# Seven small routing operations of a mixture-of-experts layer on GpSimd in place of VectorE, in a fused recurrent language-model tower

## The chip, the cores and the metric

The kernel runs on one core of one Trainium2 chip. The metric is the device time of one execution in microseconds (us). The core has five engines that run their own instruction streams and meet at semaphores: TensorE (PE, with its weight loads PEld), VectorE (DVE), ScalarE (ACT), GpSimd (POOL) and SyncE (SP).

## What is computed

The input is 8 sequences of 256 token numbers. Three layers follow one another, with 64 features between them:

```python
# 1. token layer: nine rows of the table around each id, one linear map
gathered = emb[clip(x[..., None] + offsets)]              # 9 rows of 64
h = einsum('btkh,ohk->bto', gathered, W) + b
# 2. two recurrent layers of 256 units over the 256 time steps, then a map back to 64
pre = inp @ W_ih.T + (b_ih + b_hh);  h_t = tanh(pre_t + h_{t-1} @ W_hh.T)
h = h + (rnn_1(rnn_0(layernorm(h))) @ fc_w.T + fc_b)
# 3. eight experts, the best two of each token
n = layernorm(h)
probs = softmax(n @ router_w.T);  rw, re = top_k(probs, 2);  rw = rw / rw.sum()
combine = zeros(N, 8).at[arange(N), re].set(rw)
h = h + n + sum_e combine[:, e] * (gelu(n @ w1[e] + b1[e]) @ w2[e] + b2[e])
```

With two experts chosen, the two normalised weights depend only on the difference g of the two largest logits: they are 0.5 + 0.5 tanh(g/2) and 0.5 + 0.5 tanh(-g/2).

## The kernel before, in words

Time is cut into 16 tiles of 16 steps; a tile has 128 rows (16 steps by 8 sequences), one on each partition. The work is written as periods. In period i the first recurrent layer (layer 0) does the 16 steps of tile i; the second (layer 1) follows five steps behind; part `a` gathers and prepares tile i+1; `f1` ends the recurrence of tile i-1 and normalises it; `f2` routes tile i-2 through the experts. The table's rows for tile i+2 are fetched by an indirect DMA that GpSimd issues. Periods -1, 0, 1, 2 and 14, 15, 16, 17 are written out, periods 3 to 13 are a hardware loop. Period 16 has no layer 0, and period 17 has `f2` alone, for the last tile.

The order on each engine is written by hand. One step of a layer is a circle: TensorE adds the recurrent product (`recurrent`, matmuls on L465), VectorE transposes the result from PSUM (`turn`, L347, the tile z), ScalarE takes the tanh (L268, the tile hid), and TensorE goes on with it. Two such circles run, one for each layer. In each step s every engine does layer 0's part, then `filler(i, has, s, 0)`, then layer 1's part, then `filler(i, has, s, 1)`. All other work of the period sits in these fillers, at places (s, b); TensorE numbers them w = 2s + b.

The routing chain of a tile, before:
- TensorE computes the logits at w = 2; VectorE takes the eight largest (L387) at (2, 1) and their places (L391) at (3, 0).
- VectorE computes the two differences `gap` (L395, L396) at (3, 1); the places as float `top_f` (L402) at (4, 0).
- ScalarE takes the tanh `rw` (L300) at (4, 0); VectorE makes `share` = 0.5 rw + 0.5 (L405) at (4, 1).
- VectorE makes `c1` and `c2` (L409, L411) at (5, 0) and (5, 1): for each expert, share if its number is the chosen one, else 0.
- VectorE adds them to `comb` (L415) at (6, 0) and splits off two remainders (L418 at (6, 1), L421 at (7, 1)), so that three bf16 parts carry the fp32 weight.
- TensorE transposes `comb` at w = 19 (L580), ScalarE copies it (L308), TensorE spreads it over the partitions, VectorE multiplies the experts' activations by it (L427).

VectorE reads `h2_ps` from PSUM bank `bank_f` in L370 at (7, 0); the transpose at w = 19 writes into the same bank. Since VectorE works in order, the semaphore `comb_done` of L421 at (7, 1) also told TensorE that L370 was over.

GpSimd, before, does in each period, in this order: `gather` (copy of 128 row numbers L219, a drain, the indirect DMA L221; waits `win_t`, the transposes of the tile before, w = 11); the two operations of `f1` (L234, L236, wait `st2`, VectorE's L376); three of `a` (L241, L243, L245); and `hx` (L250, waits `xn2_done` and `o_done` of the tile before). It has no routing work. A helper `waits_apart` puts a wait that is always met ahead of the real one, so that the two are instructions of their own; `reach` leaves out waits for zero. Waits inside the loop compare with a register, worked out on the engine's queue (L165).

Of the kernel before, what the change touches and what calls it, by code (L numbers as in the profile page):

```python
# [8 lines left out]
ALU = mybir.AluOpType  # L9
# [24 lines left out]
def hi(ap):  # L34

    return ap.bitcast(BF16)[..., 1::2]


def build(nc, ids, table, conv_w, conv_b, wih0, whh0, bias0, wih1, whh1, bias1_rows, one_rows,
          fc_w, fc_b, router, w1, b1, w2, b2, ident, sel, expert_no, out):  # L40
    out_v = out.rearrange("b t d -> t b d")
    with ExitStack() as ctx:
# [50 lines left out]
        top = sb("top", [TOK, 8])  # L93
        top_i = sb("top_i", [TOK, 8], U32)
        top_f = sb("top_f", [TOK, 2])
        gap = sb("gap", [TOK, 2])
        rw = sb("rw", [TOK, 2])
        share = sb("share", [TOK, 2])
        c1 = sb("c1", [TOK, EXPERTS])
        c2 = sb("c2", [TOK, EXPERTS])  # L100
        comb = sb("comb", [TOK, COMB // EXPERTS, EXPERTS])
# [59 lines left out]
        def reach(eng, semaphore, value):  # L161

            if isinstance(value, int) and value <= 0:
                return
            eng.wait_ge(semaphore, value)  # L165

        def waits_apart(eng, *waits):


            waits = [(semaphore, v if isinstance(v, int) else eng.to_reg(v)) for semaphore, v in waits]  # L170
            eng.wait_ge(init_done, 8)
            for semaphore, value in waits:
                reach(eng, semaphore, value)
# [33 lines left out]
        @block.gpsimd  # L207
        def _(pool):
            nc.gpsimd.memset(half_neg[:], -0.5).then_inc(init_done, 1)
            nc.gpsimd.memset(xn[:, D:D + 2], 1.0).then_inc(init_done, 1)  # L210
            nc.gpsimd.memset(xn2[:, D:D + 1], 1.0).then_inc(init_done, 1)
            pool.wait_ge(init_done, 8)
            pool.wait_ge(starts_ready, 1)

            def gather(t):

                reach(pool, win_t, t)
                reach(pool, gathered, 16 * t)
                nc.gpsimd.tensor_copy(row_now[:], start_row[:, bass.ds(t, 1)])  # L219
                pool.drain()  # L220
                pool.indirect_dma_start(out=window[:, :], out_offset=None, in_=table,  # L221
                                        in_offset=bass.IndirectOffsetOnAxis(ap=row_now[:, 0:1], axis=0)
                                        ).then_inc(gathered, 16)

            gather(0)
            pool.wait_ge(ld_misc, 16)

            def body(i, has):
                if has["gather"]:
                    gather(i + 2)  # L230
                if has["f1"]:
                    t = i - 1
                    waits_apart(pool, (st2, t + 1))
                    nc.gpsimd.tensor_scalar(ve2[:], mv2[:, 1:2], EPS, None, ALU.add).then_inc(var2, 1)  # L234
                    pool.wait_ge(var2, t + 1)
                    nc.gpsimd.tensor_tensor(rs2[:], ve2[:], half_neg[:], ALU.pow).then_inc(rs2_done, 1)  # L236
                if has["a"]:
                    t = i + 1

                    pool.wait_ge(h_sb, t + 1)  # L240
                    nc.gpsimd.tensor_tensor(h_all[:, bass.ds(t * D, D)], h_now[:], fc_bias[:], ALU.add).then_inc(h_saved, 1)  # L241
                    waits_apart(pool, (st1, t + 1))
                    nc.gpsimd.tensor_scalar(ve1[:], mv1[:, 1:2], EPS, None, ALU.add).then_inc(var1, 1)  # L243
                    pool.wait_ge(var1, t + 1)
                    nc.gpsimd.tensor_tensor(rs1[:], ve1[:], half_neg[:], ALU.pow).then_inc(rs1_done, 1)  # L245
                if has["f1"]:
                    t = i - 1
                    pool.wait_ge(xn2_done, t + 1)
                    reach(pool, o_done, t)
                    nc.gpsimd.tensor_tensor(hx[:], h2[:], xn2[:, 0:D], ALU.add).then_inc(hx_done, 1)  # L250

            periods(pool, body)


        @block.scalar
        def _(ac):
# [14 lines left out]
            def filler(i, has, s, b):  # L271
                at = (s, b)
                if has["a"]:
                    t = i + 1
                    if at == (6, 0):
                        ac.wait_ge(win_t, t + 1)
                        nc.scalar.copy(winT[0:64, 4, :], win4_ps).then_inc(win_sb, 1)  # L277
                    if at == (6, 1):
                        nc.scalar.copy(winT[:, 0:2, :], winT_ps[:, 0:2, :]).then_inc(win_sb, 1)
                    if at == (7, 0):  # L280
                        nc.scalar.copy(winT[:, 2:4, :], winT_ps[:, 2:4, :]).then_inc(win_sb, 1)
                    if at == (9, 1):
                        ac.wait_ge(conv_done, t + 1)
                        reach(ac, h_saved, t)
                        reach(ac, xn_done, t)
                        nc.scalar.copy(h_now[:], h_ps).then_inc(h_sb, 1)
                    if at == (14, 0):
                        ac.wait_ge(xT_t, t + 1)
                        nc.scalar.copy(xT[:], xT_ps).then_inc(xT_sb, 1)
                if has["f1"]:  # L290
                    t = i - 1
                    if at == (14, 1):
                        ac.wait_ge(x2T_t, t + 1)
                        nc.scalar.copy(x2T[:], x2T_ps).then_inc(x2T_sb, 1)
                if has["f2"]:
                    t = i - 2
                    if at == (4, 0):
                        ac.wait_ge(gap_done, t + 1)
                        reach(ac, share_done, t)
                        nc.scalar.activation(rw[:], gap[:], ACT.Tanh, scale=0.5).then_inc(rw_done, 1)  # L300
                    if at in ((4, 1), (5, 0), (5, 1), (7, 1)):
                        g = ((4, 1), (5, 0), (5, 1), (7, 1)).index(at)
                        if g == 0:
                            ac.wait_ge(u_done, t + 1)
                        nc.scalar.activation(act[:, g, :], u_ps[:, g, :], ACT.Gelu).then_inc(act_done, 1)  # L305
                    if at == (10, 0):
                        ac.wait_ge(combT_t, t + 1)
                        nc.scalar.copy(combT[:], combT_ps).then_inc(combT_sb, 1)  # L308
# [14 lines left out]
        def _(dve):  # L323
# [25 lines left out]
            def filler(i, has, s, b):  # L349
# [32 lines left out]
                if has["f2"]:  # L382
# [5 lines left out]
                    if at == (3, 0):  # L388

                        waits_apart(dve, (top_done, t + 1))  # L390
                        nc.vector.max_index(top_i[:], top[:], logit_ps).then_inc(index_done, 1)  # L391
                    if at == (3, 1):
                        dve.wait_ge(index_done, t + 1)
                        reach(dve, rw_done, t)
                        nc.vector.tensor_tensor(gap[:, 0:1], top[:, 0:1], top[:, 1:2], ALU.subtract)  # L395
                        nc.vector.tensor_tensor(gap[:, 1:2], top[:, 1:2], top[:, 0:1], ALU.subtract).then_inc(gap_done, 1)  # L396

                    if at == (4, 0):
                        nc.vector.tensor_copy(top_f[:], top_i[:, 0:2]).then_inc(topi_done, 1)  # L402
                    if at == (4, 1):
                        dve.wait_ge(rw_done, t + 1)
                        nc.vector.tensor_scalar(share[:], rw[:], 0.5, 0.5, ALU.mult, ALU.add).then_inc(share_done, 1)  # L405
                    if at == (5, 0):
                        dve.wait_ge(share_done, t + 1)
                        dve.wait_ge(topi_done, t + 1)
                        nc.vector.tensor_scalar(c1[:], eno_sb[:], top_f[:, 0:1], share[:, 0:1], ALU.is_equal, ALU.mult)  # L409
                    if at == (5, 1):  # L410
                        nc.vector.tensor_scalar(c2[:], eno_sb[:], top_f[:, 1:2], share[:, 1:2], ALU.is_equal, ALU.mult).then_inc(c12, 1)  # L411
                    if at == (6, 0):
                        dve.wait_ge(c12, t + 1)
                        reach(dve, combT_t, t)
                        nc.vector.tensor_tensor(comb[:, 0, :], c1[:], c2[:], ALU.add).then_inc(comb_hi, 1)  # L415
                    if at == (6, 1):
                        dve.wait_ge(comb_hi, t + 1)
                        nc.vector.tensor_tensor(comb[:, 1, :], comb[:, 0, :], hi(comb[:, 0, :]), ALU.subtract).then_inc(comb_rest, 1)  # L418
                    if at == (7, 1):
                        dve.wait_ge(comb_rest, t + 1)  # L420
                        nc.vector.tensor_tensor(comb[:, 2, :], comb[:, 1, :], hi(comb[:, 1, :]), ALU.subtract).then_inc(comb_done, 1)  # L421
                    if at in ((11, 1), (12, 0), (13, 0), (13, 1)):

                        g = ((11, 1), (12, 0), (13, 0), (13, 1)).index(at)
# [25 lines left out]
        def _(pe):  # L450
# [58 lines left out]
            def filler(i, has, s, b):  # L509
# [53 lines left out]
                if has["f2"]:  # L563
# [7 lines left out]
                    if w in (4, 5, 6, 8):  # L571
# [4 lines left out]
                        if g == PAIRS - 1:  # L576
                            last.then_inc(u_done, 1)
                    if w == 19:
                        pe.wait_ge(comb_done, t + 1)
                        turn(combT_ps, comb[:].rearrange("p c e -> p (c e)")).then_inc(combT_t, 1)  # L580
                    if w == 22:
# [72 lines left out]
```

## Time and profile before

| | us |
|---|---|
| median of 3 runs | 341.59 (340.61 to 343.08) |
| the profiled execution: its time | 340.75 |
| the profiled execution: span from first to last instruction | 338.6 |
| busy: PE / DVE / ACT / POOL | 286.7 / 177.5 / 144.7 / 56.6 |
| one period of the loop (149.85 to 167.22) | 17.37 |

All times in the rows are from the profiled execution, in us from the start of its span; the time of that execution is 2.15 us more than the span. An operation on a timeline has its start, its duration, its engine and line, the names out<-in, and in brackets the idle time of the engine ahead of it with what ended it. In the list of groups, "busy" is the sum and "mean ns" is one instruction. The idle time of an engine that is off the path costs nothing.

### The profile page before, as it was taken

Reading aid. Unit: us, or ns where it says so; the run is one execution under the profiler, and the core shown is the slowest. Engines: PE = TensorE matmul, PEld = TensorE weight load, DVE = VectorE, ACT = ScalarE, POOL = GpSimd, SP = SyncE. Lnnn points to the kernel's source line nnn. Section 1 sums busy time; section 2 is a strip of 40 time slices with the busy share of each in tenths; the row PEclk is TensorE's granted clock in tenths of the full one; section 3 lists DMA queues with packets and bytes.
Section 4 is the critical chain, followed back from the end, with each engine's and each line's share of the span. In section 5 each row is a group of like instructions: output and inputs, shape, how many; then the busy total and the mean of one; then the engine's idle time right before and its main releaser. Section 6 shows DMA issues by size and latency. Waiting matters only on the chain.

```text
span 338.6 us, 29003 instructions
## 1 busy us (share of the span) xinstructions
PE 286.7 (85%) x12848; PEld 221.3 (65%) x12848; DVE 177.5 (52%) x904; ACT 144.7 (43%) x706; POOL 56.6 (17%) x135
## 2 busy tenths in 40 slices
PE   5487877777869999999999999999999987777765
PEld 5365656565647777777777777777777766555543
DVE  1124444443545666565756565656566654444443
ACT  1124443423535545455545454546464544334321
POOL 2201030210211303030303030303030300200000
PEclk9569999979999999999999999999999999999965
DMA  7301010100100101010101010101010100000000
GB/s 211 69 2 41 5 40 6 39 4 8 43 5 4 35 4 35 4 35 4 35 4 35 4 35 4 35 4 35 4 35 4 35 6 4 7 8 4 10 2 11
DMA packets 7132, 7.68 MB, mean 23 GB/s; under 512 B 4836, under 2 KB 5926, under 8 KB 7087
## 3 DMA queue, kind: packets, MB, share of 16 engines
q0 software_dynamic: 1280, 4.72, 4.9%
q1 hardware_dynamic: 4780, 2.04, 2.5%
q8 instruction: 38, 0.62, 0.8%
q10 hardware_dynamic: 1026, 0.25, 0.3%
q14 instruction: 8, 0.06, 0.1%
HBM read 6.48 MB, written 0.52 MB: 21 GB/s over the span
## 4 chain that ended last, share of the span: by engine, by line
PE 67%; issue 11%; DVE 11%; ACT 8%; DMA 2%; POOL 1%; POOLq 0%; DVEq 0%
PE pre L465 50%; DVE z L347 9%; ACT hid L268 8%; PE bank_u L472 6%; PE bank_t L477 4%; PE bank_f L477 2%; PE bank_a L477 2%; DMA window<-in_table,row_now 2%; PE bank_a L472 1%; PE bank_f L505 1%; PE bank_t L472 1%; DMA ids_sb<-in_ids 0%; DVE actc L427 0%; POOL window L221 0%; PE bank_f L472 0%
## 5 line engine op out<-in xcount | busy, mean ns | idle before, releaser
L465 PE MATMUL pre<-whh,hid 128*32 128x64 f32 (+3 forms) x8192 | 217.7, 224 | 30.3 <-issue 12.8
L347 DVE STREAM_TRANSPOSE z<-pre 128x64 f32<-128x64 f32 x512 | 127.8, 250 | 140.6 <-PE pre L465 126.1
L465 PEld LDWEIGHTS pre<-whh,hid 128*32 128x32 f32 (+3 forms) x8192 | 138.7, 100 | 81.2 <-ACT hid L268 46.2
L268 ACT ACTIVATE hid<-z 128x16 f32<-128x16 f32 x512 | 110.5, 216 | 170.5 <-DVE z L347 161.9
L465 PE MATMUL pre<-wih_sb,hid 128*32 128x64 f32 x1024 | 40.0, 222 | 1.9 <-issue 1.9
L472 PE MATMUL bank_u<-x2T,w_sb 65*32 65x128 f32 x512 | 26.2, 282 | 1.2 <-issue 0.9
L465 PEld LDWEIGHTS pre<-wih_sb,hid 128*32 128x32 f32 x1024 | 25.3, 112 | 2.4 <-issue 2.2
L465 PE MATMUL pre<-wih_sb,xT 66*32 66x64 f32 x512 | 22.4, 223 | 2.0 <-issue 1.7
L472 PE MATMUL bank_a<-conv_sb,winT 128*32 128x64 f32 (+1 forms) x640 | 21.6, 227 | 0.3 <-ACT winT L277 0.3
L465 PE MATMUL pre<-bias,ones 128*32 128x64 f32 x512 | 21.5, 221 | 0.4 <-issue 0.4
L219 POOL COPY row_now<-start_row 128x1 uint32 (+1 forms) x16 | 2.9, 183 | 113.2 <-PE bank_a L477 111.1
L472 PE MATMUL bank_u<-w_sb,actc 128*32 128x64 f32 x512 | 19.6, 235 | 1.3 <-DVE actc L427 1.0
L221 POOL DMA_INDIRECT window<-in_table,row_now x16 | 17.6, 1098 | 14.3 <-issue 14.3
L427 DVE TENSOR_TENSOR actc<-act,bank_t 128x128 f32<-128x128 f32 x64 | 17.2, 276 | 1.6 <-PE bank_t L472 1.6
L250 POOL TENSOR_TENSOR hx<-h,xn 128x64 f32<-128x64 f32 x16 | 5.1, 321 | 75.2 <-DVE o_sb L432 75.2
L477 PE MATMUL bank_t<-id_sb,window 128*128 128x128 f32 x64 | 14.5, 311 | 2.8 <-DMA window<-in_table,row_now 2.5
L305 ACT ACTIVATE act<-bank_u 128x128 f32<-128x128 f32 x64 | 16.1, 262 | 0.9 <-PE bank_u L472 0.9
L465 PEld LDWEIGHTS pre<-wih_sb,xT 66*32 66x32 f32 x512 | 14.6, 112 | 2.8 <-issue 2.1
L472 PEld LDWEIGHTS bank_u<-w_sb,actc 128*32 128x32 f32 x512 | 11.9, 115 | 4.4 <-DVE actc L427 4.1
L472 PEld LDWEIGHTS bank_a<-conv_sb,winT 128*32 128x32 f32 (+1 forms) x640 | 14.0, 113 | 0.9 <-ACT winT L277 0.8
L465 PEld LDWEIGHTS pre<-bias,ones 128*32 128x32 f32 x512 | 14.2, 111 | 0.7 <-issue 0.7
L472 PEld LDWEIGHTS bank_u<-x2T,w_sb 65*32 65x32 f32 x512 | 13.0, 114 | 1.5 <-issue 1.1
(68 smaller groups left out, 219.1 us busy)
## 6 DMA issues: line engine op xcount, KB each, us to landing
whh<-in_whh SPq DMA_DIRECT2D x2, 256.0 KB, 3.4
out<-o_sb SPq DMA_DIRECT2D x16, 32.0 KB, 1.8
wih_sb<-in_wih SPq DMA_DIRECT2D x1, 256.0 KB, 3.4
window<-in_table,row_now POOLq DMA_INDIRECT x16, 3.7
w_sb<-in_w SPq DMA_DIRECT2D x2, 128.0 KB
sel_f<-in_sel SPq DMA_DIRECT2D x1, 144.0 KB
conv_sb<-in_conv_w ACTq DMA_DIRECT2D x1, 128.0 KB
bias<-in_bias_rows SPq DMA_DIRECT2D x1, 128.0 KB, 3.9
```

Source lines behind the costliest of these rows:

```text
L219: nc.gpsimd.tensor_copy(row_now[:], start_row[:, bass.ds(t, 1)])
L221: pool.indirect_dma_start(out=window[:, :], out_offset=None, in_=table, in_offset=bass.IndirectOffsetOnAxis(ap=row_now[:, 0:1], axis=0)).t ...
L250: nc.gpsimd.tensor_tensor(hx[:], h2[:], xn2[:, 0:D], ALU.add).then_inc(hx_done, 1)
L268: nc.scalar.activation(hid[l][:, :, BATCH * (slot + 1):BATCH * (slot + 2)], z[l][:, :, BATCH * q:BATCH * (q + 1)], ACT.Tanh).then_inc(stat ...
L305: nc.scalar.activation(act[:, g, :], u_ps[:, g, :], ACT.Gelu).then_inc(act_done, 1)
L347: nc.vector.transpose(z[l][:], pre[l][slot // SUB % 2][:, 0:D].rearrange("p (c x) -> p c x", c=KT)).then_inc(turned[l], 1)
L427: nc.vector.tensor_tensor(actc[:, g, :], act[:, g, :], cb_ps[:, g, :], ALU.mult).then_inc(actc_done, 1)
L465: last = mm(dst[32 * j:32 * j + left.shape[-1], 0:D], left, right[:, j * D:(j + 1) * D], start=start, stop=stop, skip_group_check=True)
L472: last = mm(dst[c:c + 32], left[:, c:c + 32], right, start=start, stop=stop, skip_group_check=True)
L477: return nc.tensor.transpose(dst, left, id_sb[:])
L505: last = mm(h2_ps[j * ROWS:(j + 1) * ROWS], hid[1][:, k, BATCH + j * ROWS:BATCH + (j + 1) * ROWS], fc_sb[:, k, :], start=(k == 0), stop=(k ...
```

## The change

The seven operations `gap` (two), `top_f`, `share` and `comb` (three) leave VectorE's fillers and stand as one block at the head of GpSimd's period, before `gather`. VectorE keeps the maxima, the index search, `c1` and `c2`. Both `gap` operations now raise `gap_done`, so ScalarE waits for 2t + 2. TensorE's transpose at w = 19 gets a wait on `h2_done` of its own, in front of the one on `comb_done`.

```diff
             def body(i, has):                                  # GpSimd
+                if has["f2"]:
+                    t = i - 2
+                    pool.wait_ge(index_done, t + 1)
+                    reach(pool, rw_done, t)
+                    nc.gpsimd.tensor_tensor(gap[:, 0:1], top[:, 0:1], top[:, 1:2], ALU.subtract).then_inc(gap_done, 1)
+                    nc.gpsimd.tensor_tensor(gap[:, 1:2], top[:, 1:2], top[:, 0:1], ALU.subtract).then_inc(gap_done, 1)
+                    nc.gpsimd.tensor_copy(top_f[:], top_i[:, 0:2]).then_inc(topi_done, 1)
+                    waits_apart(pool, (rw_done, t + 1))
+                    nc.gpsimd.tensor_scalar(share[:], rw[:], 0.5, 0.5, ALU.mult, ALU.add).then_inc(share_done, 1)
+                    pool.wait_ge(c12, t + 1)
+                    reach(pool, combT_t, t)
+                    nc.gpsimd.tensor_tensor(comb[:, 0, :], c1[:], c2[:], ALU.add).then_inc(comb_hi, 1)
+                    pool.wait_ge(comb_hi, t + 1)
+                    nc.gpsimd.tensor_tensor(comb[:, 1, :], comb[:, 0, :], hi(comb[:, 0, :]), ALU.subtract).then_inc(comb_rest, 1)
+                    pool.wait_ge(comb_rest, t + 1)
+                    nc.gpsimd.tensor_tensor(comb[:, 2, :], comb[:, 1, :], hi(comb[:, 1, :]), ALU.subtract).then_inc(comb_done, 1)
                 if has["gather"]:
                     gather(i + 2)
...
                     if at == (4, 0):                           # ScalarE
-                        ac.wait_ge(gap_done, t + 1)
+                        ac.wait_ge(gap_done, 2 * t + 2)
...
-                    if at == (3, 1):                           # VectorE
-                        dve.wait_ge(index_done, t + 1)
-                        reach(dve, rw_done, t)
-                        nc.vector.tensor_tensor(gap[:, 0:1], ...)
-                        nc.vector.tensor_tensor(gap[:, 1:2], ...).then_inc(gap_done, 1)
-                    if at == (4, 0):
-                        nc.vector.tensor_copy(top_f[:], ...).then_inc(topi_done, 1)
-                    if at == (4, 1):
-                        dve.wait_ge(rw_done, t + 1)
-                        nc.vector.tensor_scalar(share[:], ...).then_inc(share_done, 1)
...
-                    if at == (6, 0):
-                        dve.wait_ge(c12, t + 1)
-                        reach(dve, combT_t, t)
-                        nc.vector.tensor_tensor(comb[:, 0, :], ...).then_inc(comb_hi, 1)
-                    if at == (6, 1):
-                        dve.wait_ge(comb_hi, t + 1)
-                        nc.vector.tensor_tensor(comb[:, 1, :], ...).then_inc(comb_rest, 1)
-                    if at == (7, 1):
-                        dve.wait_ge(comb_rest, t + 1)
-                        nc.vector.tensor_tensor(comb[:, 2, :], ...).then_inc(comb_done, 1)
...
                     if w == 19:                                # TensorE
+                        pe.wait_ge(h2_done, t + 2 if has["f1"] else t + 1)
                         pe.wait_ge(comb_done, t + 1)
```

## Rows read from the trace of the kernel before

**Rows 1.** The page, chain of work that ended last: by engine, by line

```profile
PE 67%; issue 11%; DVE 11%; ACT 8%; DMA 2%; POOL 1%; POOLq 0%; DVEq 0%
```

**Rows 2.** Chain in order of time (start, us, what), one period

```profile
158.66 0.26 DVE z L347
...
161.98 0.26 DVE z L347
```

**Rows 3.** Timeline of VectorE in the same period

```profile
157.60 0.16 DVE L391 FIND_INDEX8 top_i<-top,bank_f 128x8 uint32<-128x8 f32 x1
...
158.83 0.13 DVE L402 CAST top_f<-top_i 128x2 f32<-128x2 uint32 x1
159.10 0.25 DVE L347 STREAM_TRANSPOSE z<-pre 128x64 f32<-128x64 f32 x1
...
159.87 0.25 DVE L409 TENSOR_SCALAR c<-eno_sb,top_f,share 128x8 f32<-128x8 f32 x1
160.14 0.25 DVE L347 STREAM_TRANSPOSE z<-pre 128x64 f32<-128x64 f32 x1
160.31 0.25 DVE L411 TENSOR_SCALAR c<-eno_sb,top_f,share 128x8 f32<-128x8 f32 x1
```

**Rows 4.** Timeline of TensorE: products ahead of those transposes, and two other transposes

```profile
158.63 0.41 PE L465 MATMUL pre<-whh,hid 128*32 128x64 f32 x16
...
159.66 0.41 PE L465 MATMUL pre<-whh,hid 128*8 128x64 f32 x16
...
164.45 0.30 PE L477 MATMUL bank_f<-id_sb,comb 128*72 128x128 f32 x1
...
175.07 0.55 PE L477 MATMUL bank_t<-id_sb,window 128*128 128x128 f32 x3
```

**Rows 5.** Groups of VectorE by form: largest and smallest of the seven

```profile
L405 DVE TENSOR_SCALAR share<-rw 128x2 f32<-128x2 f32 x16 | 2.6, 163 | 0.2 <-ACT rw L300 0.2
...
L395 DVE TENSOR_TENSOR gap<-top 128x1 f32<-128x1 f32 x16 | 1.9, 120 | 0.2 <-DVE top_i L391 0.2
```

**Rows 6.** Timeline of ScalarE

```profile
159.10 0.20 ACT L300 ACTIVATE rw<-gap 128x2 f32<-128x2 f32 x1
...
165.01 0.21 ACT L286 COPY h_now<-bank_a 128x64 f32<-128x64 f32 x1
```

**Rows 7.** Timeline of GpSimd

```profile
161.77 1.10 POOL L221 DMA_INDIRECT window<-in_table,row_now  x1 [0.90 <-issue]
163.49 0.23 POOL L234 TENSOR_SCALAR ve<-mv 128x1 f32<-128x1 f32 x1 [0.62 <-DVE mv L376]
163.80 0.57 POOL L236 TENSOR_TENSOR rs<-ve,half_neg 128x1 f32<-128x1 f32 x1
165.41 0.32 POOL L241 TENSOR_TENSOR h_all<-h_now,fc_bias 128x64 f32 x1 [1.03 <-ACT h_now L286]
```

**Rows 8.** Groups of GpSimd by form: the copy of the row numbers

```profile
L219 POOL COPY row_now<-start_row 128x1 uint32 x11 | 2.0, 183 | 72.0 <-PE bank_a L477 72.0
```

**Rows 9.** Timeline of VectorE in the last two periods

```profile
326.61 0.18 DVE L376 BATCH_NORM_AGGREGATE mv<-stats 128x2 f32<-128x6 f32 x1
327.86 0.32 DVE L381 TENSOR_SCALAR xn<-h,mv,rs 128x64 f32<-128x64 f32 x1 [1.07 <-POOL rs L236]
...
330.72 0.17 DVE L391 FIND_INDEX8 top_i<-top,bank_f 128x8 uint32<-128x8 f32 x1
...
331.83 0.29 DVE L409 TENSOR_SCALAR c<-eno_sb,top_f,share 128x8 f32<-128x8 f32 x1
332.03 0.28 DVE L411 TENSOR_SCALAR c<-eno_sb,top_f,share 128x8 f32<-128x8 f32 x1
```

**Rows 10.** The same stretch: GpSimd's answer, and TensorE's transpose of comb

```profile
326.95 0.22 POOL L234 TENSOR_SCALAR ve<-mv 128x1 f32<-128x1 f32 x1 [7.26 <-DVE mv L376]
...
332.98 0.43 PE L477 MATMUL bank_f<-id_sb,comb 128*72 128x128 f32 x1 [0.56 <-DVE comb L421]
```

**Rows 11.** One line's instructions on TensorE's queue: register arithmetic

```profile
L165 PEldq ALU_OP  x242: 32/32/42, 77.8 to 273.8; - x121
```

More of the change, by code:

```diff
@@ L391, in filler @@
                         nc.vector.max_index(top_i[:], top[:], logit_ps).then_inc(index_done, 1)
-                    if at == (3, 1):
-                        dve.wait_ge(index_done, t + 1)
-                        reach(dve, rw_done, t)
-                        nc.vector.tensor_tensor(gap[:, 0:1], top[:, 0:1], top[:, 1:2], ALU.subtract)
-                        nc.vector.tensor_tensor(gap[:, 1:2], top[:, 1:2], top[:, 0:1], ALU.subtract).then_inc(gap_done, 1)
-                    if at == (4, 0):
-                        nc.vector.tensor_copy(top_f[:], top_i[:, 0:2]).then_inc(topi_done, 1)
-                    if at == (4, 1):
-                        dve.wait_ge(rw_done, t + 1)
-                        nc.vector.tensor_scalar(share[:], rw[:], 0.5, 0.5, ALU.mult, ALU.add).then_inc(share_done, 1)
                     if at == (5, 0):
@@ L411, in filler @@
                         nc.vector.tensor_scalar(c2[:], eno_sb[:], top_f[:, 1:2], share[:, 1:2], ALU.is_equal, ALU.mult).then_inc(c12, 1)
-                    if at == (6, 0):
-                        dve.wait_ge(c12, t + 1)
-                        reach(dve, combT_t, t)
-                        nc.vector.tensor_tensor(comb[:, 0, :], c1[:], c2[:], ALU.add).then_inc(comb_hi, 1)
-                    if at == (6, 1):
-                        dve.wait_ge(comb_hi, t + 1)
-                        nc.vector.tensor_tensor(comb[:, 1, :], comb[:, 0, :], hi(comb[:, 0, :]), ALU.subtract).then_inc(comb_rest, 1)
-                    if at == (7, 1):
-                        dve.wait_ge(comb_rest, t + 1)
-                        nc.vector.tensor_tensor(comb[:, 2, :], comb[:, 1, :], hi(comb[:, 1, :]), ALU.subtract).then_inc(comb_done, 1)
                     if at in ((11, 1), (12, 0), (13, 0), (13, 1)):
```

## The prediction
> **What bounds the kernel now.** I read the chain that ended last first. TensorE has 67% of it, VectorE and ScalarE together 19%, and GpSimd 1% [rows 1]. So GpSimd is free for more work, and VectorE is on the path only where it is one station of the circle product, transpose, tanh. Then I read the same chain in order of time through one period, because the shares say nothing of where the seven operations stand. They come behind the index search of 157.60 [rows 3] and ahead of TensorE's transpose of 164.45 [rows 4]. While they run the chain goes through VectorE only twice, at 158.66 and 161.98, each time for a transpose of the circle [rows 2]. None of the seven is in the chain in this period.
>
> Third, VectorE's own order: does a routing operation hold up the transpose behind it? The transpose at 159.10 has the cast of L402 (158.83 to 158.96) ahead of it [rows 3], but the product that it reads ends at 158.63 + 0.41 = 159.04 [rows 4], so it started 0.06 us behind the product, with the cast long over. The one at 160.14 stands 0.07 us behind the product that ends at 160.07, although `c1` ended at 160.12. So the delay behind the product is the same whatever filler stands between. The reader should see that VectorE's fillers lie in idle time.
>
> **What leaves VectorE.** Seven operations a tile, 120 to 163 ns each [rows 5], about 1 us a tile and some 15.6 us over 16 tiles. If all of it were on the path, 15.6 us would be won. By the 0.06 and 0.07 us above, the transposes behind them wait for TensorE, so in the fourteen periods that have both layers and `f2` (2 to 15) I take 0. The bounds are 0 and a gain of 0.1 us a period, 1.4 us in all (0.1 being more than the whole delay of a transpose behind its product). What is late next is TensorE itself, which this does not touch.
>
> **What GpSimd does in a steady period.** I work out its times from the index search, which ends at 157.76 in that period [rows 3]. GpSimd answers VectorE 0.16 us later (L376 ends at 326.79, L234 starts at 326.95) [rows 9, 10]. A tiny GpSimd operation lies between the copy's 183 ns [rows 8] and the 128x64 `h_all` with 0.32 us [rows 7]; the nearest row in kind and size is L234 with 0.23 us [rows 7]. An operation that waits for the one ahead starts 0.08 us behind it (163.72 to 163.80) [rows 7]. Both gaps are then done at 157.92 + 0.46 = 158.38. ScalarE takes them at 159.10 behind a tanh of its own [rows 6], so there is 0.7 us of cover, and `rw` stays where it was. It ends at 159.30. GpSimd answers ScalarE 0.19 us later (165.22 to 165.41) [rows 6, 7]; `share` then runs from 159.49 to 159.72, and VectorE sees it 0.03 us later (in the last periods L234 starts at 326.95 [rows 10], L236 with the steady period's distance 0.31 and duration 0.57 [rows 7] ends at 327.83, and L381 starts at 327.86 [rows 9]). `c1` started at 159.87 [rows 3]. That is the tightest place of the change: a slack of 0.12 us. I take 0 here and keep the other end for a rival.
>
> `comb` needs `c2`, which ends at 160.56 [rows 3]: 160.72 with the answer, three operations of 0.23 and two handovers of 0.08, done at 161.57. It is read at 164.45 [rows 4], so nearly 3 us of cover, and 0 on the path.
>
> **What is queued behind on GpSimd.** The gather now starts behind `comb`, at about 161.65. Its DMA instruction started at 161.77 with 0.90 us of issue ahead of it, and its copy of 0.18 ahead of that, so at 160.69 [rows 7, 8]. It is some 1.0 us later: the DMA instruction at 162.75 to 163.85 in place of 161.77 to 162.87. The rows of the table were used at 175.07 [rows 4]; with 3.7 us from issue to landing, the median of the gather's issues, they are there before 168. Cover 7 us, cost 0. L234 then starts at about 163.95 in place of 163.49, and L236 ends at 164.8 in place of 164.37; `h_all` still waits for ScalarE's copy, which ends at 165.22, so from there on GpSimd is where it was [rows 6, 7]. The normalisation that reads L236 is at (11, 0), three places behind the transpose of 164.45 at w = 19; it is covered, too. SyncE's queue is not touched.
>
> **The wait added on TensorE.** `h2_done` is raised by the filler at (7, 0) and asked for at (9, 1), over four turns later, at 164.45 [rows 4], so it is never waited for. It costs at most what the queue needs: 32 ns of register arithmetic [rows 11] and a semaphore instruction, some 0.05 us in each of fourteen periods, 0.7 us. At least it is 0, where TensorE's queue runs ahead of the array. Behind it stand the transpose of `comb` and the next step's product. I take 0.02 us a period, 0.3 us in all.
>
> **The end of the program, where nothing covers the routing.** In period 17 the chain is the routing itself. Before: the index search ends at 330.89, the transpose of `comb` starts at 332.98 [rows 9, 10], 2.09 us. After, step by step: answer 0.16, two gaps 0.46 (331.51), ScalarE 0.03 and its 0.20 for `rw` (331.74), answer 0.19, `share` 0.23 (332.16), answer 0.03: `c1` at 332.19 in place of 331.83. `c1` and `c2` as before end 0.48 us later (332.67). Answer 0.16, three operations and two handovers 0.85 (333.68), TensorE 0.06: 333.74 in place of 332.98, which is +0.76 us. With 0.18 us an operation and handovers of 0.03 it is +0.3, with 0.32 an operation +1.3; both ends are kept. In period 16 L421 stood ahead of L376, which starts at 326.61 [rows 9]; without it L376 and all behind it may start earlier, by half of an operation of 0.15 us at most (two that follow overlap), and I take -0.07.
>
> On 128x8, VectorE's own operations took 0.28 and 0.29 us in this stretch with two scalars to read [rows 9], and GpSimd's L234 on 128x1 0.22 [rows 10], so the rows show no clear loss by engine. The Trainium skill, in GPSIMD Engine Reference, section Engine selection, says that elementwise work belongs on VectorE, and that GpSimd is about two times slower with two inputs. By that rule the six operations of the chain at the end would cost twice what VectorE took, some 0.3 us each, and the last period would lose 1.3 us in place of 0.76, for a time of about 343.1 us; in the steady period the rule speaks against the change only if the path sees it.
>
> **Sum.** 0 - 0.07 + 0.3 + 0.76 = about +1.0 us. On the profiled execution: span 338.6 to 339.6, time 340.75 to 341.7. That execution was 0.84 us under the median of the runs, so against the median 341.59 I forecast 342.5 us. A change of 1% (3.4 us) is about what a measurement of this kernel can tell from none, so this is a "no change" with a small loss in it.
>
> **Rivals.**
> Slower: `share` comes too late for `c1`. It decides from 0.57 us between the end of `rw` (159.30) and the start of `c1` (159.87). `c1` stands in front of layer 1's transpose at 160.14, which has only 0.02 us behind the end of `c1`; what `c1` is late, that transpose, its tanh and TensorE's next layer-1 product are late. With 0.32 us for `share`, 0.16 for a second wait instruction, and 0.08 to VectorE beside the 0.19, it is 0.75 us, 0.18 us late; fourteen periods give 2.5 us, and 342.5 + 2.5 = 345.0. For: the slack is small, and GpSimd's times are rough. Against: each of the three has a row that is shorter. Chance 0.13.
>
> Faster: the transposes start earlier with fewer instructions on VectorE's queue, although the trace shows them waiting for TensorE. 0.1 us a period gives 342.5 - 1.4 = 341.1. For: 1 us a period goes from an engine that is a station of the circle. Against: the equal 0.06 and 0.07 us. Chance 0.10.
>
> The gather comes too late, or the longer written-out GpSimd code stalls its own queue: 7 us of cover at the first; a stall of 1 us or so in one period would be hidden too, except at the end, where it adds itself: 343.5. Chance 0.04. The forecast has 0.73.
>
> **How the numbers follow.** The forecast's own range comes from the end (+0.3 to +1.3) and TensorE's wait (0 to 0.7): 341.8 to 343.5. To hold 8 in 10 with both rivals and an uncertain median (the three runs lie 2.5 us apart) I reach to 340.8 below and 345.0 above. Faster by over 1% (under 338.2) would need 0.3 us a period and has 0.04; slower by over 1% (over 345.0) is the outer half of the late `share` and some of the unknown, 0.11; the rest is 0.85.
>
> **What would show it.** VectorE's busy time falls by about 15 us and GpSimd's rises by about 25 us (7 x 16 operations of 0.23). A period of the loop stays at 17.37 us within 0.05. `rw` starts with no wait for `gap`, at the same distance from layer 0's tanh. `c1` starts 0.18 us behind its transpose's start; if it shows idle time ended by GpSimd's L-line of `share`, the slower rival holds. The last period's stretch from index search to transpose of `comb` is 2.85 us in place of 2.09. I am wrong if the period of the loop changes by over 0.1 us, in either direction.

## The result, and the profile after

The change is faster: 340.05 us (median of 20 runs) against 342.64 us for the kernel before (20 runs), a ratio of 0.9934 with a 95% interval of 0.9915 to 0.9953. By this ratio the gain is 2.3 us, between 1.6 and 2.9; the two medians differ by 2.6. Every ratio here leaves out executions that took over 1.5% more than the quickest of their kernel. I had forecast a small loss. The profiled execution of the change took 341.16 us with a span of 339.2 us, which is more than the median of its kernel, and the one before (340.75 us) took less than the median of its own; the two spans alone would mislead.

The head of the page of the kernel after (busy us, share of the span, instructions), and its chain:

```profile
PE 286.2 (84%) x12848; PEld 221.3 (65%) x12848; DVE 169.3 (50%) x792; ACT 144.1 (42%) x706; POOL 77.2 (23%) x247
...
PE 67%; issue 11%; DVE 10%; ACT 8%; DMA 2%; POOL 1%; POOLq 0%; DVEq 0%
```

VectorE's busy time fell by 8.2 us and GpSimd's rose by 20.6. The chain has nearly the shares of [rows 1], so the page does not tell where the time went. What tells is the loop. These are the distances from L370 (L386 after) to the same operation one period later, worked out from the starts in each trace:

```
                     periods 4 to 13, 9 distances   one period   rest of the span
before                        156.22                  17.358          182.4
after                         155.20                  17.244          184.0
```

A period lost 0.114 us; over the loop's eleven that is 1.25 us. Laid over each other, all 32 transposes of a period stand at the same distance behind their products in both kernels, but for three. (The distance is counted from the modelled end of the last of a product's 16 matmuls to the start of its transpose; the other 29 are 0.05 to 0.09 us in both.) First the kernel before, timeline of VectorE around steps 7 and 8 (this stretch lies right behind [rows 2] and no distance was taken from it for the prediction):

```profile
161.98 0.25 DVE L347 STREAM_TRANSPOSE z<-pre 128x64 f32<-128x64 f32 x1 [0.40 <-PE pre L465]
162.19 0.23 DVE L370 TENSOR_TENSOR h<-bank_f,h_all 128x64 f32<-128x64 f32 x1
162.51 0.25 DVE L347 STREAM_TRANSPOSE z<-pre 128x64 f32<-128x64 f32 x1
```

and TensorE's recurrent products ahead of them:

```profile
161.41 0.43 PE L465 MATMUL pre<-whh,hid 128*32 128x64 f32 x16
...
161.84 0.42 PE L465 MATMUL pre<-whh,hid 128*24 128x64 f32 x16
```

The product of layer 0 ends at 161.84 and its transpose starts at 161.98, 0.14 us later in place of 0.07. That of layer 1 ends at 162.26, L370 at 162.42, and the transpose starts at 162.51, 0.25 us behind its product. Now the same in the kernel after, VectorE:

```profile
163.37 0.25 DVE L363 STREAM_TRANSPOSE z<-pre 128x64 f32<-128x64 f32 x1 [0.37 <-PE pre L457]
163.58 0.22 DVE L386 TENSOR_TENSOR h<-bank_f,h_all 128x64 f32<-128x64 f32 x1
163.78 0.25 DVE L363 STREAM_TRANSPOSE z<-pre 128x64 f32<-128x64 f32 x1
...
164.88 0.25 DVE L363 STREAM_TRANSPOSE z<-pre 128x64 f32<-128x64 f32 x1 [0.17 <-PE pre L457]
```

and TensorE:

```profile
162.87 0.43 PE L457 MATMUL pre<-whh,hid 128*32 128x64 f32 x16
163.29 0.42 PE L457 MATMUL pre<-whh,hid 128*24 128x64 f32 x16
...
164.37 0.41 PE L457 MATMUL pre<-whh,hid 128*32 128x64 f32 x16
```

The distances of step 7 are 0.07 and 0.07 us (163.30 to 163.37, 163.71 to 163.78). At step 8, layer 1's is 0.10 (164.78 to 164.88) where it was 0.07 before. GpSimd of the kernel after:

```profile
159.40 0.19 POOL L233 TENSOR_TENSOR gap<-top 128x1 f32<-128x1 f32 x1 [3.50 <-DVE top_i L407]
159.55 0.19 POOL L234 TENSOR_TENSOR gap<-top 128x1 f32<-128x1 f32 x1
159.68 0.19 POOL L235 CAST top_f<-top_i 128x2 f32<-128x2 uint32 x1
160.93 0.19 POOL L237 TENSOR_SCALAR share<-rw 128x2 f32<-128x2 f32 x1 [1.06 <-ACT rw L316]
162.10 0.21 POOL L240 TENSOR_TENSOR comb<-c 128x8 f32<-128x8 f32 x1 [0.98 <-DVE c L413]
162.38 0.20 POOL L242 TENSOR_TENSOR comb<-comb 128x8 f32<-128x8 f32 x1
162.66 0.20 POOL L244 TENSOR_TENSOR comb<-comb 128x8 f32<-128x8 f32 x1
162.92 0.18 POOL L219 COPY row_now<-start_row 128x1 uint32 x1
164.01 1.11 POOL L221 DMA_INDIRECT window<-in_table,row_now  x1 [0.90 <-issue]
```

All late transposes lie under the gather's DMA instruction: in the kernel before it covers 161.77 to 162.87 [rows 7], in the kernel after 164.01 to 165.12. The late ones of the kernel before are those at 161.98 and 162.51, that of the kernel after the one at 164.88. Counted from L370's start the instruction moved from -0.42 to +0.43 us. So two theories stand against each other. G: the gather's DMA instruction holds up the circle while it runs, and the change gains because it pushes the gather to a better place. D: VectorE gains because seven operations are gone.

### The profile page after: what moved, and what is told of

Same layout as the page of the kernel before. It is cut to its first block, busy times and chain, and to the rows that moved or that the text cites. A ratio compares the mean times of both kernels' runs of the same rounds, so it can differ in the third digit from the quotient of the medians.

```text
span 339.2 us, 29057 instructions
## 1 busy us (share of the span) xinstructions
PE 286.2 (84%) x12848; PEld 221.3 (65%) x12848; DVE 169.3 (50%) x792; ACT 144.1 (42%) x706; POOL 77.2 (23%) x247
## 4 chain that ended last, share of the span: by engine, by line
PE 67%; issue 11%; DVE 10%; ACT 8%; DMA 2%; POOL 1%; POOLq 0%; DVEq 0%
PE pre L457 50%; DVE z L363 9%; ACT hid L284 8%; PE bank_u L464 5%; PE bank_t L469 4%; DMA window<-in_table,row_now 2%; PE bank_a L464 2%; PE bank_a L469 2%; PE bank_f L469 2%; PE bank_f L497 1%; DMA ids_sb<-in_ids 0%; PE bank_t L464 0%; DVE actc L419 0%; POOL window L221 0%; PE bank_f L464 0%
## 5 line engine op out<-in xcount | busy, mean ns | idle before, releaser
L457 PE MATMUL pre<-wih_sb,hid 128*32 128x64 f32 x1024 | 41.0, 221 | 3.9 <-issue 3.9
L233 POOL TENSOR_TENSOR gap<-top 128x1 f32<-128x1 f32 x16 | 3.1, 194 | 60.9 <-DVE top_i L407 60.8
```

Of the source, the lines that this page charges most:

```text
L233: nc.gpsimd.tensor_tensor(gap[:, 0:1], top[:, 0:1], top[:, 1:2], ALU.subtract).then_inc(gap_done, 1)
L457: last = mm(dst[32 * j:32 * j + left.shape[-1], 0:D], left, right[:, j * D:(j + 1) * D], start=start, stop=stop, skip_group_check=True)
```

## The experiments

Each row below the first was timed beside the kernel before on one chip: rows 2 to 5 on one, 6 to 8 on a second, 9 to 11 on a third. The last two columns come from the profiled execution and are in us.

| kernel | ratio to before (95%) | period | start of the gather's DMA behind L370 |
|---|---|---|---|
| the change | 0.9934 (0.9915 to 0.9953) | 17.244 | +0.43 |
| gather waits for comb_rest | 1.0070 (1.0040 to 1.0101) | 17.527 | +0.87 |
| change, gather first | 1.0008 (0.9975 to 1.0042) | 17.366 | -0.41 |
| gather behind rs1 | 0.9983 (0.9954 to 1.0012) | 17.283 | +5.86 |
| change, last tile on VectorE | 0.9949 (0.9912 to 0.9985) | 17.239 | +0.43 |
| gather waits for comb_hi | 0.9924 (0.9896 to 0.9952) | 17.245 | +0.43 |
| the change again | 0.9920 (0.9893 to 0.9947) | 17.233 | +0.42 |
| rows fetched by SyncE | 0.9973 (0.9946 to 0.9999) | 17.215 | none |
| before against itself | 1.0011 (0.9962 to 1.0059) | 17.361 | -0.42 |
| gather waits for comb_hi, again | 0.9995 (0.9958 to 1.0031) | 17.252 | +0.44 |
| the change, third | 0.9967 (0.9929 to 1.0004) | 17.232 | +0.42 |

**The gather alone, a little later.** The kernel before with one more wait:

```diff
+                if has["gather"] and has["f2"]:
+                    pool.wait_ge(comb_rest, i - 1)
                 if has["gather"]:
                     gather(i + 2)
```

> The kernel before, all seven operations on VectorE; GpSimd's gather only waits for comb_rest (the second comb operation) first, in periods 2 to 13. That moves its DMA instruction some 1.0 us later, to about where the change puts it, and nothing else. Theory G (the gain of the loop comes from the gather's 1.1 us DMA instruction, which held up VectorE's two transposes of step 7 and has moved away): the loop's period falls from 17.36 to about 17.24 us, the two transposes start 0.07 us behind their products in place of 0.14 and 0.24, and the time falls by at least 1.3 us. Theory D (the gain comes from VectorE having seven operations fewer): the period stays at 17.36 and the time at that of before.

Both theories missed: the kernel became slower, by 0.7% or 2.4 us, and the period 17.53. The wait put the DMA instruction further than meant, at +0.87 us behind L370, where the change has +0.43. VectorE of this kernel:

```profile
165.53 0.25 DVE L349 STREAM_TRANSPOSE z<-pre 128x64 f32<-128x64 f32 x1 [0.19 <-PE pre L467]
165.71 0.14 DVE L378 BATCH_NORM_AGGREGATE mv<-stats 128x2 f32<-128x6 f32 x1
166.31 0.51 DVE L349 STREAM_TRANSPOSE z<-pre 128x64 f32<-128x64 f32 x2 [0.46 <-PE pre L467]
```

its TensorE:

```profile
165.51 0.41 PE L467 MATMUL pre<-whh,hid 128*32 128x64 f32 x16
...
166.09 0.42 PE L467 MATMUL pre<-whh,hid 128*16 128x64 f32 x16
```

and its GpSimd:

```profile
165.59 1.10 POOL L221 DMA_INDIRECT window<-in_table,row_now  x1 [0.90 <-issue]
```

Step 7 is clean now (0.07 and 0.07 us), as G said. But layer 1's product of step 8 ends at 165.92, VectorE has nothing to do from 165.85 on, and the transpose starts at 166.31, 0.39 us behind it. TensorE itself was not held: it began the next product at 166.09, long before. What G lacked is that its loss depends on which product ends where in the 1.1 us. D has no answer to a lateness that moves with the gather while VectorE's program stays the same.

**The change with the gather back in its old place.**

```diff
                     nc.gpsimd.tensor_scalar(share[:], rw[:], 0.5, 0.5, ALU.mult, ALU.add).then_inc(share_done, 1)
+                if has["gather"]:
+                    gather(i + 2)
+                if has["f2"]:
+                    t = i - 2
                     pool.wait_ge(c12, t + 1)
...
-                if has["gather"]:
-                    gather(i + 2)
```

> The change, but with GpSimd's gather between share and the three comb operations, so that its DMA instruction starts again about 1.3 us behind the transposes of w = 11, where it was before. VectorE's program is that of the change. Theory G: the period is about 17.36 again, transposes of step 7 late again by 0.14 and 0.24 us, and the time near that of before plus the loss at the end (0.4 us). Theory D: the period stays at 17.24 and the time is that of the change, 0.7% under before.

G holds: the period is 17.366, although VectorE has the short program, and the ratio is 1.0008. The late transposes of step 7 are back. VectorE, then TensorE, of this kernel:

```profile
162.74 0.25 DVE L365 STREAM_TRANSPOSE z<-pre 128x64 f32<-128x64 f32 x1 [0.44 <-PE pre L459]
162.96 0.22 DVE L388 TENSOR_TENSOR h<-bank_f,h_all 128x64 f32<-128x64 f32 x1
163.28 0.25 DVE L365 STREAM_TRANSPOSE z<-pre 128x64 f32<-128x64 f32 x1
```

```profile
162.18 0.43 PE L459 MATMUL pre<-whh,hid 128*32 128x64 f32 x16
162.61 0.42 PE L459 MATMUL pre<-whh,hid 128*24 128x64 f32 x16
```

0.13 and 0.25 us behind the products (162.61 to 162.74, 163.03 to 163.28). Taking seven operations from VectorE is worth nothing in the loop: 17.366 with the gather at -0.41, 17.358 in the kernel before with it at -0.42.

**The gather much later.** `gather(i + 2)` moved behind L245 (rs1), the routing on VectorE.

```diff
-                if has["gather"]:
-                    gather(i + 2)
                 if has["f1"]:
...
                     nc.gpsimd.tensor_tensor(rs1[:], ve1[:], half_neg[:], ALU.pow).then_inc(rs1_done, 1)
+                if has["gather"]:
+                    gather(i + 2)
```

> The kernel before, with the gather behind GpSimd's rs1 operation (part a), some 6.3 us later in the period; all seven operations stay on VectorE. Theory G: the transposes of step 7 start 0.07 us behind their products; what is won depends on the transposes of steps 12 to 14, on which the 1.1 us then falls, and there TensorE is the chain: period between 17.2 and 17.3. Theory D: 17.36. In the last two periods nothing changes, so G expects a time at or below that of the change.

17.283: two thirds of the gain. Step 7 is clean and now the two transposes of step 13 are late: they start 0.12 and 0.15 us behind their products. (Layer 0's transpose of step 0 starts 0.14 us behind its product, too, but it lies outside the gather's DMA instruction: TensorE's semaphore update came on time there, 0.04 us behind the product, and VectorE's own queue was at the loop's register instruction until 0.05 us before the start.) The time (0.9983, its interval reaches from -1.6 to +0.4 us) fits -0.8 us from the loop; no difference from before is shown by it. G had also expected a time at or below that of the change. That did not come: the change has 0.9934, though on another occasion.

**The end of the program.** The change, with the operations of period 17 on VectorE and those of all others on GpSimd:

```diff
-                if has["f2"]:
+                if has["f2"] and has["f1"]:                    # GpSimd
...
+                    if at == (3, 1) and not has["f1"]:         # VectorE, and so on for the other six
+                        dve.wait_ge(index_done, t + 1)
+                        reach(dve, rw_done, t)
+                        nc.vector.tensor_tensor(gap[:, 0:1], top[:, 0:1], top[:, 1:2], ALU.subtract).then_inc(gap_done, 1)
+                        nc.vector.tensor_tensor(gap[:, 1:2], top[:, 1:2], top[:, 0:1], ALU.subtract).then_inc(gap_done, 1)
```

> The change, with the seven operations of period 17 (the last tile) back on VectorE, the other fifteen tiles on GpSimd. Period 17 has nothing beside the routing: from the end of the index search to TensorE's transpose of comb the change took 2.51 us and before 2.09. Both theories: 2.1 us in that stretch and a time 0.4 us under that of the change; the loop's period stays at 17.24.

The stretch is 1.97 us in place of 2.52, the period 17.239. That is 0.13 us less than both theories expected: `gap` starts 0.03 us behind the index search, where it started 0.24 us behind it in the kernel before. VectorE in it:

```profile
331.35 0.17 DVE L407 FIND_INDEX8 top_i<-top,bank_f 128x8 uint32<-128x8 f32 x1
331.55 0.16 DVE L411 TENSOR_TENSOR gap<-top 128x1 f32<-128x1 f32 x1
...
333.17 0.17 DVE L433 TENSOR_TENSOR comb<-comb 128x8 f32<-128x8 f32 x1
```

The time, 0.9949 with 0.36% to either side, was not taken beside the change, and 0.4 us can't be told from it. The price at the end is shown by the rows, not by the times.

**The gather in the change's place, nothing moved.**

```diff
+                if has["gather"] and has["f2"]:
+                    pool.wait_ge(comb_hi, i - 1)
                 if has["gather"]:
                     gather(i + 2)
```

> The kernel before, all seven operations on VectorE; the gather waits for comb_hi (the first comb operation, 0.43 us ahead of the second), so its DMA instruction starts about 0.4 us behind L370, where the change has it. The gather that waited for comb_rest started 0.87 us behind it and made the loop's period 17.52. Theory G, in the form that the place of the 1.1 us decides: period 17.24 with VectorE's program as before, and 1.3 us under before, since the end of the program does not change. Theory D: 17.36 at best.

> The change once more, on the same chip as its neighbours. Period 17.24. By the rows of loop (-1.3 us) and end (+0.4 us) its time should be 0.9 us under before; the first comparison gave 2.3 us. If it is again 2 us or more under before, something outside the loop and the last period gains, and it should then stand below the kernel whose gather waits for comb_hi, although that has the better end.

These two ran side by side. With one wait added to the kernel before and all seven operations on VectorE, the period is 17.245 and the time 340.69 us against 343.33, a ratio of 0.9924; the change had 340.86 us, 0.9920. The gain of the loop is that of the gather's place, and the routing's move gives it by being in front of the gather on GpSimd. GpSimd of the kernel with the wait:

```profile
163.53 0.18 POOL L219 COPY row_now<-start_row 128x1 uint32 x1 [7.04 <-DVE comb L417]
164.61 1.10 POOL L221 DMA_INDIRECT window<-in_table,row_now  x1 [0.90 <-issue]
```

VectorE and TensorE of this kernel, around step 7:

```profile
163.96 0.25 DVE L349 STREAM_TRANSPOSE z<-pre 128x64 f32<-128x64 f32 x1 [0.33 <-PE pre L467]
164.18 0.23 DVE L372 TENSOR_TENSOR h<-bank_f,h_all 128x64 f32<-128x64 f32 x1
164.38 0.25 DVE L349 STREAM_TRANSPOSE z<-pre 128x64 f32<-128x64 f32 x1
```

```profile
163.46 0.43 PE L467 MATMUL pre<-whh,hid 128*32 128x64 f32 x16
...
163.89 0.42 PE L467 MATMUL pre<-whh,hid 128*24 128x64 f32 x16
```

Both transposes start 0.07 us behind their products (163.89 to 163.96, 164.31 to 164.38), although the operation L370 of the kernel before (here L372, 164.18) stands between them as before. So the 0.25 us of the kernel before was not VectorE's work on L370. The DMA instruction starts 0.43 us behind it. That this kernel should stand 0.4 us below the change is not shown (0.2 us, inside the noise).

**No gather at all.** GpSimd keeps the copy and the drain; SyncE starts a plain DMA of the same size from fixed rows, so the look-up of the tokens is left out.

```diff
-                pool.indirect_dma_start(out=window[:, :], out_offset=None, in_=table, ...).then_inc(gathered, 16)
...
+            def fetch(t):                                      # SyncE
+                reach(sp, win_t, t)
+                sp.dma_start(window[:, :], rows).then_inc(gathered, 16)
```

> The kernel before without the indirect DMA: GpSimd keeps the copy of the row numbers and the drain, and SyncE starts in its place a plain DMA of the same size, always of the first 1152 rows of the table, so the token look-up is left out. Theory G with GpSimd's descriptor work as the cause: no transpose of the circle is late by more than 0.07 us except where VectorE is busy, and the period is at or under 17.24. If the data on their way to the window were the cause, the lateness would stay somewhere in the period. Theory D: 17.36.

As G said: 17.215, and all 32 transposes start 0.05 to 0.09 us behind their products. VectorE around step 7:

```profile
166.61 0.25 DVE L357 STREAM_TRANSPOSE z<-pre 128x64 f32<-128x64 f32 x1 [0.33 <-PE pre L475]
166.83 0.23 DVE L380 TENSOR_TENSOR h<-bank_f,h_all 128x64 f32<-128x64 f32 x1
167.03 0.25 DVE L357 STREAM_TRANSPOSE z<-pre 128x64 f32<-128x64 f32 x1
```

The data still land in the same tile, so their way through memory is not the cause; the DMA instruction on GpSimd is. The trace of the kernel before says the same: the first packet of a gather starts 1.8 us after the DMA instruction, 0.7 us after the instruction's end, when the late transposes are over. 17.215 is the floor of this effect: the kernel before pays 0.143 us a period over it, the change 0.029. In time this kernel gained only 0.27%, with a rest of the span of 187.0 us, the longest of all.

**What is left over.**

> The kernel before against itself, to see what is left over besides the loop. Ratio 1.000, period 17.36. Outside the loop its first profile has 182.4 us, while seven kernels with the same written-out periods, give or take the gather and the end, have 181.6 to 187.0. If a second profile has 184 or more, the first was a short one and the written-out periods vary by this much from run to run, whatever the kernel.

> The kernel whose gather waits for comb_hi, again. The loop gives -1.3 us. If the ratio is again near 0.992 (-2.6 us), the written-out periods 0 to 2, whose gathers and code have also moved, gain as well; if it is near 0.996, the first ratio was at the lucky end of its interval.

> The change, again. Loop and end give -0.9 us, a ratio of 0.9975; 0.993 and 0.992 were measured. It should stand 0.4 us above the kernel whose gather waits for comb_hi, which loses nothing at the end.

The kernel before has a ratio of 1.0011 to itself and a second profile with 186.15 us outside the loop's nine distances, where the first had 182.4. So the written-out periods vary by nearly 4 us between two executions of one program, and a single span can't carry a difference of 1 us. Most of it lies at the start: up to L370 of period 4 the two executions of the kernel before took 110.1 and 113.6 us, three of the change 111.9, 113.7 and 114.0. The times of these last three runs scatter most (338.7 to 347.5 us for the kernel before). The kernel with the wait gave 0.9995 here, the change 0.9967. For the kernel with the wait, 0.9995 and 0.9924 lie on either side of the 0.9963 that the loop gives, so the first ratio was probably at the lucky end; the medians of all its executions this time are 341.81 us against 343.21, which is 0.9959. That the change should stand 0.4 us above it is again not seen.

## Why the prediction was wrong

The forecast was 342.5 us in place of 341.59, a loss of 0.9 us; measured was a gain of 2.3. 340.05 lies under the stated range, whose lower end was 340.8.

- **What bounds the kernel.** Held: TensorE and the circle. The reading of VectorE did not. I read the distance behind the product at two transposes of steps 4 and 5 (0.06 and 0.07), wrote that it is "the same whatever filler stands between", and used it for the whole period. At 161.98, a transpose that stands in the chain of [rows 2], it is 0.14, and it was one row away. All 32 distances, side by side, would have shown two that need a cause: 0.14 and 0.25 among thirty at 0.05 to 0.09.
- **What leaves VectorE: 0.** Right as a size, by the second and the fifth experiment. The faster rival, which laid a gain to VectorE's shorter queue, had nearly the loop's gain (1.4 us, measured 1.25) by luck, and not the cause.
- **What is queued behind on GpSimd: cost 0.** This is the step that failed. I moved the gather by 1.0 us, gave it 7 us of cover on the side of those who wait for its data, and wrote "cost 0". I did not ask whom it holds up while it runs. Measured: 0.114 us a period less, a term of -1.25 us. In place it moved 0.85 us behind L370, not 1.0.
- **The slower rival, `share`.** Ruled out: it ended at 161.12, `c1` started at 161.33, 0.18 us behind the start of its transpose as before. An operation took 0.19 us where I had 0.23, and ScalarE's answer is as read.
- **The wait on TensorE: 0.3 us.** It costs nothing that can be seen: the period of the change (17.244, 17.233, 17.232) is that of the kernel without this wait and the same place of the gather (17.245, 17.252).
- **The end: +0.76 us.** Mechanism right, size off: 0.43 us (from the index search to the transpose of `comb` 2.52 in place of 2.09). The -0.07 for an earlier L376 in period 16 did not come: it starts 0.59 us behind L370 in both kernels. The term that was mis-sized is the single operation and its handover. Timeline of GpSimd after, last period:

```profile
331.19 0.19 POOL L233 TENSOR_TENSOR gap<-top 128x1 f32<-128x1 f32 x1
331.34 0.19 POOL L234 TENSOR_TENSOR gap<-top 128x1 f32<-128x1 f32 x1
331.47 0.18 POOL L235 CAST top_f<-top_i 128x2 f32<-128x2 uint32 x1
331.93 0.19 POOL L237 TENSOR_SCALAR share<-rw 128x2 f32<-128x2 f32 x1 [0.27 <-ACT rw L316]
332.72 0.20 POOL L240 TENSOR_TENSOR comb<-c 128x8 f32<-128x8 f32 x1 [0.60 <-DVE c L413]
333.01 0.20 POOL L242 TENSOR_TENSOR comb<-comb 128x8 f32<-128x8 f32 x1
333.29 0.20 POOL L244 TENSOR_TENSOR comb<-comb 128x8 f32<-128x8 f32 x1
```

  The index search ends at 331.12 and the first `gap` starts 0.07 us later, not 0.16; the second follows 0.15 us behind the first's start, not 0.23, since it waits for nothing; an operation that waits for the one ahead starts 0.28 to 0.29 us behind it, near the forecast 0.31. On 128x8 GpSimd needs 0.20 us against the 0.17 of VectorE in the kernel whose last tile is on VectorE; by the means over the whole traces it is 0.20 to 0.21 against 0.13 to 0.15. The Trainium skill, in GPSIMD Engine Reference, section Engine selection, has GpSimd about two times slower with two inputs. On these small tiles the measured ratio is 1.2 at the end and 1.3 to 1.6 over the traces.
- **What would show it.** I had named "a period of the loop changes by over 0.1 us" as the sign of being wrong, and that is what came. VectorE's fall of 8.2 us against my 15 is because I summed durations of operations that lie partly under the transposes ahead of them: the seven sum to 15.5 us in the trace before, and 7.9 us of it lies outside all other work of VectorE. GpSimd's rose by 20.6 and not 25, since one of the seven takes 0.18 to 0.21 us there.

What stays open: with the failed step set right, the sum is still not what was measured. Loop and end give -1.25 + 0.43 = -0.8 us, and the three comparisons of the change gave -2.3, -2.7 and -1.1 us, two of them with intervals that do not reach -0.8. Something in the written-out periods may gain too (their gathers moved as well), or the times scatter more from run to run than the intervals hold. The profiles can't decide it, because the rest of the span scatters by 4 us for one and the same program. I leave it open.

## What to carry to other kernels

An instruction on an idle engine can be on the path without anybody waiting for its result: when something ahead of it in its queue moves it, ask also what runs beside it at the old place and at the new. Take the distance between a producer's end and its consumer's start for every step of a loop and look for the ones that differ; a 0.14 and a 0.25 among thirty at 0.05 to 0.09 are a lead. And when work is moved, keep one experiment that moves only what was pushed aside: here a single wait for a semaphore gave the whole gain of the loop.

## What the runs showed of the hardware

While GpSimd executes the DMA instruction of an indirect gather (1.1 us for 128 rows of 2.3 KB), some of TensorE's semaphore increments arrive late, though its matmuls go on. I worked this out from the times of the semaphore updates in the traces, over nine periods of the loop: distance from the modelled end of a recurrent product to its update (median and largest), and where in the DMA instruction the late updates fall.

```
kernel                         outside the DMA instr.   inside: largest   late updates come at (us after its start)
before                         0.044 us, 0.062          0.226             0.18, 0.70-0.72
the change                     0.044, 0.059             0.100             0.84-0.87
gather waits for comb_rest     0.044, 0.060             0.391             0.69-0.72
change, gather first           0.044, 0.060             0.231             0.17-0.18, 0.70-0.71
gather behind rs1              0.044, 0.059             0.137             0.18-0.19, 0.77-0.79
rows fetched by SyncE          0.044, 0.061             no such instr.    none
```

The late updates come at few places of the instruction, as if they were held and let go together. But the place alone does not decide. In the change a product of layer 0 that ends 0.31 to 0.32 us into the instruction has its update on time (0.044 us behind), and in the kernel whose gather waits for comb_rest a product of layer 1 that ends 0.31 to 0.34 us into it has its update 0.36 to 0.39 us late. What else decides is open. The increments of VectorE and ScalarE on the same circles stayed at 0.01 us behind the end, inside and outside. The Trainium skill, in SBUF — State Buffer, section SBUF: two separate sides, speaks of the opposite case, which no run here shows: a VectorE instruction that keeps GpSimd from writing its descriptors by holding a shared port. By what path TensorE's increments are held, no run here shows either.
